# Lane comparisons on VectorE, normalization and skip copy on ScalarE, bias of the skip as a product on TensorE

**Profiler page.** How to read it: one execution, slowest core, us unless ns; L and a number is a source line. 1 busy time by engine, 2 the same in 40 slices (tenths; PEclk the granted TensorE clock), 3 DMA queues, 4 the chain that set the end, 5 groups by cost and what they waited for, 6 DMA issues and landing times. The chain is left out here.

```text
span 1445.0 us, 17913 instructions
## 1 busy us (share of the span) xinstructions
PE 1193.5 (83%) x6229; PEld 977.3 (68%) x6229; DVE 806.7 (56%) x1742; ACT 555.7 (38%) x1017; POOL 209.4 (14%) x275
## 2 busy tenths in 40 slices
PE   2799999557988772999990988548999999999798
PEld 1566678446866662888870867436886886887698
DVE  7999989945799885422225577752232133223243
ACT  4887852126877651200004555252123113213210
POOL 5445422000000000111100000042002002001110
PEclk9899999878999875999995999858999999999999
DMA  4411113262113123422113122142002002000033
GB/s 140 140 67 50 55 58 133 86 222 104 51 63 105 55 88 136 132 73 72 57 44 121 55 74 66 55 166 77 1 1 66 0 0 65 0 0 22 33 93 104
DMA packets 49231, 105.85 MB, mean 73 GB/s; under 512 B 6139, under 2 KB 23135, under 8 KB 49166
## 3 DMA queue, kind: packets, MB, share of 16 engines
q1 hardware_dynamic: 44542, 90.39, 19.0%
q10 hardware_dynamic: 3456, 9.70, 1.8%
q0 software_dynamic: 1168, 4.95, 1.2%
HBM read 74.15 MB, written 30.87 MB: 73 GB/s over the span
## 5 line engine op out<-in xcount | busy, mean ns | idle before, releaser
L1348 PE MATMUL sums<-xl,weight 128*128 128x257 f32 x800 | 194.6, 406 | 50.9 <-DVE weight L1212 50.8
L1348 PEld LDWEIGHTS sums<-xl,weight 128*128 128x128 f32 x800 | 159.6, 203 | 85.7 <-DVE weight L1212 61.3
L1205 DVE TENSOR_TENSOR weight<-steep,weight 128x256 f32<-128x256 f32 (+1 forms) x170 | 92.4, 544 | 99.0 <-ACT weight L1293 97.8
L1348 PE MATMUL sums<-xl_high,weight 128*128 128x512 f32 (+1 forms) x400 | 105.9, 348 | 27.5 <-DVE weight L1220 27.4
L1289 ACT ACTIVATE steep<-level_t,src_col 128x256 f32<-128x256 f32 (+1 forms) x170 | 102.1, 601 | 40.9 <-DVE weight L1205 26.9
L1293 ACT ACTIVATE weight<-level_t,src_col 128x256 f32<-128x256 f32 (+1 forms) x170 | 102.6, 604 | 31.1 <-PE sums L1348 30.6
L1348 PEld LDWEIGHTS sums<-xl_high,weight 128*128 128x128 f32 x400 | 71.1, 192 | 41.0 <-DVE weight L1220 31.9
L1212 DVE SCALAR_TENSOR_TENSOR weight<-weight,table 128x256 f32<-128x256 f32 (+1 forms) x170 | 92.3, 543 | 0.0
L728 PE MATMUL banks<-weight_high,xT 128*128 128x512 f32 x240 | 87.4, 418 | 1.4 <-DVE xT L393 1.4
L1378 POOL TENSOR_TENSOR w_expert_low<-w_raw,w_expert_high 128x1536 fp32r<-128x1536 f32 x12 | 41.3, 3443 | 320.7 <-ACT w_expert_high L1373 320.7
L728 PE MATMUL banks<-skips_high,xT 128*128 128x512 f32 x240 | 86.5, 413 | 0.0
(11 more groups left out here) (252 smaller groups left out, 2635.6 us busy)
## 6 DMA issues: line engine op xcount, KB each, us to landing
xl_rows<-xl_t SPq DMA_DIRECT2D x10, 514.0 KB, 3.5
xl<-xl_rows SPq DMA_DIRECT2D x4, 1285.0 KB, 13.1
skip<-out_p SPq DMA_DIRECT2D x10, 512.0 KB, 2.9
skip_t<-skip SPq DMA_DIRECT2D x10, 512.0 KB, 4.4
h<-h SPq DMA_DIRECT2D x10, 512.0 KB, 2.9
xt_p<-h SPq DMA_DIRECT2D x10, 512.0 KB, 5.0
w_raw<-in_L_ffn_Wqk SPq DMA_DIRECT2D x6, 768.0 KB, 6.1
level_t<-levels SPq DMA_DIRECT2D x16, 256.0 KB, 4.1
```

The costliest lines, as they stand in the source:

```text
L1205: dve.tensor_tensor(weight[n % WEIGHTS][:, 0:wide], steep[n % STEEP][:, 0:wide], weight[n % WEIGHTS][:, 0:wide], ALU.max).then_inc(larger_ ...
L1348: last = pe.matmul(sums[r % 2][:, k, bank, 0:columns], of[:, k * P:(k + 1) * P], right, start=(s == 0 and i == 0), stop=(s == NB - 1 and i ...
```

**Starting point.**

- median of 3 runs: 1446.25 us (1445.58 to 1447.42)
- profiled execution, its own time: 1446.62 us
- its span: 1445.0 us, mean granted clock 0.922
- PE busy: 1193.5 us (83%)
- VectorE (DVE) busy: 806.7 us (56%)
- ScalarE (ACT) busy: 555.7 us (38%)
- GpSimd (POOL) busy: 209.4 us (14%)

**Computes.**

```python
h0 = _layernorm(x)
xl = (h0 @ W1).reshape(n, 4, 256)
alpha_src = einsum('nhc,hc->nh', xl, a_src)
alpha_dst = einsum('nhc,hc->nh', xl, a_dst)
e = leaky_relu(alpha_src[src] + alpha_dst[dst], 0.2)
m = segment_max(e, dst)
...
h = h + (h0 @ Wr1 + br1)      # "skip"; br1 is the bias of the skip
```

**Patch.** GpSimd's lane comparison of each group moves to VectorE, ahead of the four key comparisons of the same group. Normalization of x moves from GpSimd to ScalarE, as one activation with scale and bias; GpSimd makes the scale and, with two further small operations, the bias. Taking the skip out of PSUM moves from VectorE (addition of a broadcast bias) to ScalarE (a copy); in blocks 6 to 9 it stands behind the first `mark_absent` of the block. The bias is split into three bf16 parts that go through DRAM into three rows, and a matmul of three rows of ones with them opens each of the two accumulations of 512 columns of the skip.

```diff
+            sp.dma_start(bias_f[:, :], b_skip.rearrange("(p c) -> p c", p=P)).then_inc(bias_in, 16)
...
-            def normalize(b):
+            def root(b):
+
                 s = stats[:, b, :]
                 pool.wait_ge(averaged, b + 1)
                 pool.tensor_tensor(s[:, 2:3], s[:, 1:2], eps_half[:, 0:1], ALU.add).then_inc(shifted, 1)
                 pool.wait_ge(shifted, b + 1)
                 pool.tensor_tensor(s[:, 3:4], s[:, 2:3], eps_half[:, 1:2], ALU.pow).then_inc(rooted, 1)
                 pool.wait_ge(rooted, b + 1)
-                pool.tensor_scalar(xt[b % 2][:, :], xt[b % 2][:, :], s[:, 0:1], s[:, 3:4], ALU.subtract, ALU.mult
-                                   ).then_inc(xn_ready, 1)
-
-            def first_lane(g):
-                u = g % SLOTS
-                if g >= SLOTS:
-                    pool.wait_ge(summed, g - SLOTS + 1)
-                pool.tensor_scalar(lane_hot[:, u, 0, :], lane_ids[:, :], lane_f[:, g * GROUP:g * GROUP + 1], None,
-                                   ALU.is_equal).then_inc(first_lane_ready, 1)
+                pool.tensor_tensor(s[:, 4:5], s[:, 0:1], s[:, 3:4], ALU.mult).then_inc(scaled, 1)
+                pool.wait_ge(scaled, b + 1)
+                pool.tensor_tensor(s[:, 5:6], s[:, 4:5], eps_half[:, 2:3], ALU.mult).then_inc(root_ready, 1)

             pool.wait_ge(cleared, 1)
             for b in range(NB):
                 last = pool.tensor_copy(table[:, b, b * P:(b + 1) * P], ident[:, :])
             last.then_inc(looped, 1)
-            normalize(0)
-            pool.wait_ge(consts, 5)
-            pool.wait_ge(lanes_ready, 1)
-            for g in range(FIRST):
-                first_lane(g)
-                if g == 3:
-                    normalize(1)
-
-            pool.wait_ge(keys_ready, 1)
-            pool.dma_start(skip_bias[:, :], b_skip.partition_broadcast(P)).then_inc(bias_in, 16)
-            for b in range(NB):
-                for i, g in enumerate(groups_of(b)):
-                    first_lane(g)
-                    if i == 8 and b + 2 < NB:
-                        normalize(b + 2)
-                    if i == 9 and b == 0:
-
-                        pool.wait_ge(w_low, len(tiles))
-                        for u in (0, 1):
-                            last = pool.memset(xl_t[u][:, :, HID:HID + 1], 1.0)
-                        last.then_inc(ones_set, 1)
-                if len(groups_of(b)) < 9 and b + 2 < NB:
-                    normalize(b + 2)
+            root(0)
+            pool.memset(three[:, :], 1.0).then_inc(consts, 1)
+            link = Chain(pool, bias_order)
+            pool.wait_ge(bias_in, 16)
+            for i in range(3):
+                link(pool.tensor_copy(bias_parts[:, i, :], bias_f[:, :]))
+                if i < 2:
+                    link(pool.tensor_tensor(bias_f[:, :], bias_f[:, :], bias_parts[:, i, :], ALU.subtract))
+
+            spread = nc.dram_tensor("bias_spread", [3, P, F // P], BF16).ap()
+            pool.dma_start(spread.rearrange("i p c -> p i c"), bias_parts[:, :, :]).then_inc(spread_out, 16)
+            pool.wait_ge(spread_out, 16)
+            pool.dma_start(bias_rows[:, :], spread.rearrange("i p c -> i (p c)")).then_inc(rows_ready, 16)
+            root(1)
+
+            pool.wait_ge(w_low, len(tiles))
+            for u in (0, 1):
+                last = pool.memset(xl_t[u][:, :, HID:HID + 1], 1.0)
+            last.then_inc(ones_set, 1)
+            for b in range(2, NB):
+                root(b)
...
-            def take_skip(b):
-                if b == 0:
-                    dve.wait_ge(bias_in, 16)
-                else:
-                    dve.wait_ge(skip_out, 16 * b)
-                dve.wait_ge(skipped, b + 1)
-                dve.tensor_tensor(out[:, :], ps_s[:, 0:F], skip_bias[:, :], ALU.add).then_inc(skip_ready, 1)
-
             def hot(g):
                 u = g % SLOTS
                 if g >= SLOTS:
                     dve.wait_ge(summed, g - SLOTS + 1)
+                dve.tensor_scalar(lane_hot[:, u, 0, :], lane_ids[:, :], lane_f[:, g * GROUP:g * GROUP + 1], None,
+                                  ALU.is_equal)
...
                     if b == 1 and i == 0:
                         find_rest()
-                    if i == 1 and b:
-                        take_skip(b - 1)
                 if b == COUNT_BLOCKS - 1:
                     last = len(groups_of(b))
                     assert last > 9
@@ -576,7 +565,6 @@
                     if b + 1 < NB:
                         low_part(b + 1)
                     mask(first + 1)
-            take_skip(NB - 1)
...
+            def normalize(b):
+                act.wait_ge(root_ready, b + 1)
+                act.activation(xt[b % 2][:, :], xt[b % 2][:, :], ACT.Identity, scale=stats[:, b, 3:4],
+                               bias=stats[:, b, 5:6]).then_inc(xn_ready, 1)
+
+            def take_skip(b):
+                if b:
+                    act.wait_ge(skip_out, 16 * b)
+                act.wait_ge(skipped, b + 1)
+                act.activation(out[:, :], ps_s[:, 0:F], ACT.Copy).then_inc(skip_ready, 1)
+
             def lanes(g):
                 u = g % SLOTS
                 if g >= SLOTS:
@@ -641,6 +640,10 @@
             act.wait_ge(lanes_ready, 1)
             for g in range(FIRST):
                 lanes(g)
+                if g == 0:
+                    normalize(0)
+                if g == 4:
+                    normalize(1)
                 if g == 1:
                     move_xT(0)

@@ -654,10 +657,14 @@
                     lanes(g)
                     if b == 0 and i < 4:
                         split_high(next(splits))
+                    if i == 1 and b:
+                        take_skip(b - 1)
                     if i == 7:
                         keep(b)
                     if i == 8:
                         move_xT(b + 1)
+                    if i == 9 and b + 2 < NB:
+                        normalize(b + 2)
                 if b == COUNT_BLOCKS - 1:
                     act.wait_ge(table_ready, 1)
                     mark_absent(0)
@@ -665,10 +672,14 @@
                 if b >= COUNT_BLOCKS:
                     at = 2 * (b - COUNT_BLOCKS) + 2
                     mark_absent(at)
+                    take_skip(b - 1)
                     keep(b)
                     if b + 1 < NB:
                         move_xT(b + 1)
+                    if b + 2 < NB:
+                        normalize(b + 2)
                     mark_absent(at + 1)
+            take_skip(NB - 1)
...
-                pe.wait_ge(first_lane_ready, g + 1)
...
+                        if of is skips:
+                            if b == 0 and at == 0:
+                                pe.wait_ge(consts, 6)
+                                pe.wait_ge(rows_ready, 16)
+                            pe.matmul(to[:, at:at + BANK], three[:, :], bias_rows[:, at:at + BANK], start=True, stop=False)
                         for k in range(KT):
                             if b == 0 and at == 0:
                                 pe.wait_ge(w_low, first + k + 1)
                             for i, (left, right) in enumerate(pairs):
                                 last = pe.matmul(to[:, at:at + BANK], left[:, k, :], right[:, k, at:at + BANK],
-                                                 start=(k == 0 and i == 0), stop=(k == KT - 1 and i == len(pairs) - 1))
+                                                 start=(of is w_parts and k == 0 and i == 0),
+                                                 stop=(k == KT - 1 and i == len(pairs) - 1))
```

More of the change, by code:

```diff
@@ L216, in prepare @@
         sb, ps, sem = scope(nc, ctx)
-        (src_i, dst_i, part_i, grouped_i, grouped, raw_w, att, skip_bias, xl_t, out, dst_f, high_f, lane_f, minus_lane,
+        (src_i, dst_i, part_i, grouped_i, grouped, raw_w, att, xl_t, out, dst_f, high_f, lane_f, minus_lane,
          step, beyond, key, key_ids, lane_ids, key_hot, lane_hot, distance, lowest, absent) = (
             places[n] for n in (
-                "src_i", "dst_i", "part_i", "grouped_i", "grouped", "raw_w", "att", "skip_bias", "xl_t", "out", "dst_f",
+                "src_i", "dst_i", "part_i", "grouped_i", "grouped", "raw_w", "att", "xl_t", "out", "dst_f",
                 "high_f", "lane_f", "minus_lane", "step", "beyond", "key", "key_ids", "lane_ids", "key_hot",
@@ L230, in prepare @@
         stats = sb("stats_p", [P, NB, 20], FP32)
+        bias_f, bias_parts = sb("bias_f", [P, F // P], FP32), sb("bias_parts", [P, 3, F // P], BF16)
+        bias_rows, three = sb("bias_rows", [3, F], BF16), sb("three", [3, P], BF16)
         terms = sb("terms", [P, NB, 2, HEADS], FP32)
@@ L240, in prepare @@
         (src_in, dst_in, grouped_in, att_in, bias_in, consts, cleared, looped, order, lanes_ready, diag_ready,
-         base_summed, base_ready, key_hot_ready, lane_hot_ready, first_lane_ready, distance_ready, summed, added,
```

(12 more changed lines are left out.)

**Forecast.** The prediction took TensorE to bound the counting blocks and VectorE to be the chain in the last four. Terms 2.7 + 0.5 + 2.5 = +5.7 us, trimmed to +4.8, gave 1451.0 us, 8 in 10 between 1446 and 1456.

**Outcome.** Slower: a run takes 0.63% more time than it did.

The changed kernel takes 1455.72 us (median of 4 runs, 1453.11 to 1458.05) against 1446.55 us before (4 runs, 1445.58 to 1447.42): 9.2 us more, a ratio of 1.0063 (95% interval 1.0045 to 1.0081). It is slower, by 0.6%. The profiled execution is the quickest of the four: 1453.11 us, span 1451.3 us against 1445.0.

A forecast was written before the change was run, and what follows sets the result against it.

The forecast's parts named there:

- The chain of the last four blocks: Blocks 6 to 9: late skip copy delays skip products to near 215.0 us, then transposes and xT; +2.5 us in all.
- 2.1 us later: Block 6: transposes, the move of xT and its low part were forecast to come this much later.
- the masks end about 2.5 us later: Last four blocks: +0.5 us at block 6's second mask, repeated for blocks 7 to 9, summed to +2.5 us.
- Losing five skips of 1.1 us looks like a gain: Last four blocks, VectorE the chain: an apparent gain of 5.5 us, set against the skip's later place on ScalarE.
- TensorE gains two bias matmuls a block, 2.7 us in all: Blocks 0 to 5: two bias matmuls at 0.20 us or a little more, about 0.45 us a block.
- TensorE sets its pace: While edges are counted, TensorE was taken as the limit: 39.06 us busy of 40, VectorE behind it with 36.83.
- GpSimd and ScalarE are not the limit there: Counting blocks: neither engine was expected to set the pace; no time was given for them.
- VectorE's added comparisons fit behind TensorE: Six counting blocks: comparisons add 2 us a block, the skip given up saves 1.1 to 1.2; some 2 us was spare.
- The first 60 us: +0.5: VectorE and ScalarE full: 14 comparisons add about 2.4 us, normalization on ScalarE gives about 2 back.
- The way to the other side: Tail: VectorE back to back, five skips won, bias matmuls partly hidden; about 1443.5 us; faster by over 0.2% got 0.14.

**Why the prediction was right in its direction and range, and too small in its size.**

The main cause of the measured 9.2 us is the place of one ScalarE instruction. In blocks 6 to 9 the copy that takes the skip out of PSUM stands behind a table conversion, which waits for a mask on VectorE. With that move alone on the kernel before, the time was 1454.18 us against 1446.28; with the two calls exchanged in the changed kernel it was 1443.66 us.

**"Slower", 1451 us, between 1446 and 1456.** Slower is right and the range held 1455.72 us, at its upper edge. The forecast loss of 4.8 us is about half of the 9.2 measured, and its terms were off in both directions. In the profiled executions block 0's scores came 2.0 us earlier where +0.5 was forecast. The counting blocks up to the table's last addition cost 2.9 us where 2.7 was forecast, which is luck, as the cause was another. The last four blocks cost 6.5 us where 2.5 was forecast. That makes the 7.3 us at the first reduction.

**The chain of the last four blocks.** The prediction said that the copy would be done near 215.0 us, so that the skip products start 4 us late, then the transposes, xT and its low part. The trace shows that chain: the bias matmul ahead of the skip products starts at 215.92 us after 3.77 us of idle TensorE, where the products had started at 211.12. This mechanism was right. The step that failed is its size, first "2.1 us later" for the low part of xT in block 6 and then "the masks end about 2.5 us later". The low part started 5.1 us late (222.37 us against 217.30), and the second mask of block 6 ended 3.4 us late (235.03 against 231.65), where 0.5 was forecast. From the table's last addition, 0.85 us late (208.09 against 207.24), to the first reduction, 7.33 us late (298.14 against 290.81), the four blocks lost 6.5 us. With the bias matmul and the 0.85 us of the counting blocks ahead of them, the skip products started 5.1 us late and not 4. Besides, two things were left out of the term, and one was sized too low.

First, left out: the load of x sits in SyncE's queue behind the store of the skip. With the late copy both go out late, and VectorE waited 3.66 us for x in block 6 and 3.57 us in block 7, where it had not waited. SyncE's rows of the changed kernel in block 6:

```profile
215.89 0.32 SPq L307 DMA_DIRECT2D skip<-out_p  x1
216.25 0.43 SPq L286 DMA_DIRECT2D xt<-in_x  x1
```

The load of x stood at 209.77 us before and stands at 216.25 us. In block 6 this wait decided nothing, since VectorE then still waited 0.68 us for xT. In block 7 it did:

```profile
241.43 0.81 ACT L595 ACTIVATE xT<-banks 128x768 fp32r<-128x768 f32 x1 [1.54 <-PE banks L720]
...
243.98 0.90 DVE L391 TENSOR_TENSOR xT<-banks,xT 128x768 fp32r<-128x768 f32 x1
```

xT was ready at 242.24 us, and the low part started at 243.98, behind the late statistics of x. An estimate from these rows is 1.6 us: the difference of 1.74 us less some 0.14 us, which in the rows on the counting blocks below lies between the end of a comparison and the matmuls that wait for it.

Second, left out: TensorE's clock. The granted clock is 1.00 (2.4 GHz) up to the wait and 0.66 as a mean of the five us after it, a mix of 1.2 and 2.4 GHz; the kernel before has 1.00 in both:

```profile
210.00:215.00 5.00, 2.15 (x10) 1.39 (x8) 4.72 (x13) 2.91 (x4) 0.00 (x0) 1.00 0.00 0
215.00:220.00 5.00, 4.08 (x11) 3.05 (x12) 1.62 (x11) 1.89 (x2) 0.00 (x0) 0.66 0.66 208
```

After the idle 3.77 us ten products took 3.98 us (216.23 to 220.21). At the usual 0.23 us each they would take 2.3, so the clock cost 1.7 us. The Trainium skill, "TensorE: Matmul & The Clock Gate", section "What's actually happening", says that a gate lets through a share of the clock's pulses that is set by how busy the array has been recently. The rows here agree: 0.43 us from one product to the next behind the wait and 0.23 us ahead of it.

Third, sized too low: the wait comes again. TensorE waited 1.50, 3.16 and 1.50 us for the copy in blocks 7, 8 and 9, as each copy waits for a later mask, and that mask for the low part of xT that the wait before had delayed. Blocks 6 to 7, 7 to 8 and 8 to 9 became 3.5, 1.6 and 2.5 us longer.

**"Losing five skips of 1.1 us looks like a gain."** It is one, once the order allows it: with the copy ahead of the conversion the time from block 6's scores to block 9's was 54.1 us against 56.3 before the change, and 51.8 with the bias matmuls left out as well. The first of the five was not worth anything, as it lay in the time in which VectorE waits for the table conversion.

**"TensorE gains two bias matmuls a block, 2.7 us in all."** Wrong in the counting blocks. Without the 20 bias matmuls the changed kernel took 1456.19 us, and a counting block 26.2 us on average, as with them. The step that failed is "TensorE sets its pace": 39.06 us busy of 40 was taken for a full engine. TensorE sets the pace in the middle of a counting block, but it waits behind the block's scores, and the modelled ends of overlapping matmuls filled those waits in the busy time.

**"GpSimd and ScalarE are not the limit there", and VectorE's added comparisons fit behind TensorE.** Wrong for ScalarE, and for one comparison in twelve. A counting block went from 25.6 to 26.2 us on average, 2.6 us over the five from block 0's scores to block 5's. The rows divide a block into three parts. Behind its scores a block goes through ScalarE: the copy of the products, lane comparisons, the copy of xT, lane comparisons, and after them now the normalization of a later x, with the next lane comparisons behind it. The counting matmuls of that group, the third behind the scores, wait for these. Before, behind the scores of block 3 (at 141.89 us):

```profile
147.50 0.62 ACT L619 ACTIVATE lane_hot<-distance,one 128x384 bf16<-128x384 bf16 x1
...
148.87 0.78 PE L682 MATMUL banks<-key_hot,lane_hot 128*128 128x360 bf16 x4
```

After (scores at 141.45 us):

```profile
146.06 1.01 ACT L600 ACTIVATE xt<-xt,stats_p 128x768 f32<-128x768 f32 x1
...
147.98 0.62 ACT L618 ACTIVATE lane_hot<-distance,one 128x384 bf16<-128x384 bf16 x1
...
148.74 0.77 PE L693 MATMUL banks<-key_hot,lane_hot 128*128 128x360 bf16 x4
```

Before, the comparisons are done 0.75 us ahead of the matmuls; now 0.14 us, so TensorE takes them as soon as they are there, 7.29 us behind the scores and not 6.98. From there to the next block's scores it is 14.33 us in both kernels, TensorE's pace. The scores themselves take 4.49 us and not 4.32, as one lane comparison (0.16 us) stands between them. The other eleven comparisons and the skip's copy cost nothing here. In the kernel without bias matmuls the three parts are 7.30, 14.33 and 4.49 us. So the failed step is that ScalarE has room everywhere. This is read from the rows; no run moved the normalization alone.

**"The first 60 us: +0.5."** Wrong in sign: block 0's scores come 2.0 us earlier (62.90 against 64.94). Some of it is not the change: 0.66 us stands already in the first VectorE instruction that waits for input data (11.94 us against 12.60). In the other kernels with the whole change or most of it these scores come at 63.22 to 63.88 us. The comparisons made VectorE's groups longer (2.63 us against 2.48), but normalization took 1.03 us on ScalarE in place of 3.23 on GpSimd, and key comparisons that had taken 1.68 us for four beside GpSimd's normalization now all take 0.98. The Trainium skill, "SBUF — State Buffer", section "Terms", says that VectorE and GpSimd share a pair of ports under an exclusive lock for a whole instruction. This case's rows agree that the two hold each other up, but not for a whole instruction of GpSimd: in the kernel before, four mask operations took 6.50 us with a normalization of 4.26 us beside them and 5.92 us without, so VectorE lost 0.58 us.

**The way to the other side.** The prediction's rival was that the tail stays back to back and the skips are won, about 1443.5 us. It did not come to pass in the changed kernel, and is what the kernel does with the two calls exchanged: 1443.66 us.

What is left open: the trace of the changed kernel shows 7.6 us more in the stage and its median 9.2 us more in all. The profiled execution was the quickest of four, and there is no trace of a slower one.

**What to carry to other kernels.**

When work moves to a less busy engine, look at what stands ahead of it in that engine's order: an instruction that frees a single buffer must not stand behind one that waits for a far later event, however idle the engine is. Even 1 us of work on an engine that is idle for a quarter of the time costs where the next instruction on it is waited for, as the normalization did. Follow what the freed buffer lets go, through every queue that has its own order: here one late copy held back matmuls, the transposes among them, and a load that only shared the store's queue. And take a busy share of 98% on TensorE for a bound only where the rows show its instructions at their own pace, since overlapping ends fill short waits.

**What the runs showed of the hardware that was not expected.**

A bf16 matmul of three rows in the middle of fp32r ones costs more than its neighbours. Four starts on TensorE in block 6 of the changed kernel:

```profile
222.48 0.40 PE L743 MATMUL banks<-skips_high,xT 128*128 128x512 f32 x1
222.81 0.38 PE L738 MATMUL banks<-bias_rows,three 3*128 3x512 bf16 x1
223.13 0.50 PE L743 MATMUL banks<-skips_high,xT 128*128 128x512 f32 x1
223.47 0.40 PE L743 MATMUL banks<-skips_low,xT 128*128 128x512 f32 x1
```

From start to start it is otherwise 0.23 us between two products. Here it is 0.33 us up to the bias matmul, 0.32 us from it to the next product and 0.34 us to the one behind, though the bias matmul has the same 512 columns. So each bias matmul puts 0.53 us into the row of products (0.99 us less the two steps of 0.23 that stood there anyway), two of them 1.06 us a block; the trace does not say whether the type or the three rows make the difference. With the copy ahead, a block from 7 to 9 was 1.1 us shorter without them (18.34 us against 17.25 from the scores of block 7 to those of block 8).

GpSimd's smallest operations can take seven times as long beside VectorE's masks. Three of its four operations on 128x1 in block 7 of the changed kernel:

```profile
244.14 0.19 POOL L335 TENSOR_TENSOR stats_p<-stats_p,eps_half 128x1 f32<-128x1 f32 x1 [21.02 <-DVE stats_p L382]
...
245.04 1.35 POOL L339 TENSOR_TENSOR stats_p<-stats_p 128x1 f32<-128x1 f32 x1
246.47 1.38 POOL L341 TENSOR_TENSOR stats_p<-stats_p,eps_half 128x1 f32<-128x1 f32 x1
```

The first took 0.19 us; the two multiplications, which take 0.19 us in block 6, took 1.35 and 1.38 us once the masks had begun (244.80 us). ScalarE waited 5.65 us there for the statistics and for them. This did no harm, as the transposes that need the result came later.

The same wait did not always cost the clock: 3.77 us of idle TensorE in block 6 brought it down, 3.16 us in block 8 of the same execution did not (granted 1.00 from 255 to 265 us).
